# Two further groups of dummy matmuls in the attention stage of a convolution, attention and mixture-of-experts kernel on eight cores

**Trace summary.** The page is one execution under the profiler, slowest core; times in us unless marked ns, Lnnn a source line. Parts: engine busy times, 40 slices in busy tenths (PEclk is TensorE's granted clock), DMA queues, the critical chain, the costliest instruction groups (busy, mean ns, idle before and its releaser), DMA issues.

```text
span 273.9 us, 5103 instructions; the slowest of 8 cores (268.6 to 273.9 us)
## 1 busy us (share of the span) xinstructions
PE 253.3 (92%) x1685; PEld 151.4 (55%) x1685; DVE 238.3 (87%) x631; ACT 199.3 (73%) x353; POOL 62.1 (23%) x102
## 2 busy tenths in 40 slices
PE   6899999989999999888978879989998989999995
PEld 2555665555555556547712526446574656666552
DVE  1589988798999999889998997879977999999875
ACT  1168888882689989988897496969775667696662
POOL 7300000515000000015756663601151030101000
PEclk9999999999999999999999986999999999999999
DMA  6999996800000000000000000233235807174550
GB/s 162 298 317 311 326 328 225 248 6 0 1 0 2 0 1 2 1 2 0 0 2 0 2 1 0 100 140 134 105 81 188 266 2 265 20 249 120 220 225 31
DMA packets 11930, 30.00 MB, mean 110 GB/s; under 512 B 2200, under 2 KB 5504, under 8 KB 11904
## 3 DMA queue, kind: packets, MB, share of 16 engines
q1 hardware_dynamic: 11904, 29.69, 33.2%
HBM read 27.98 MB, written 1.71 MB: 108 GB/s over the span
## 4 chain that ended last, share of the span: by engine, by line
PE 54%; SPq 12%; DMA 12%; DVE 8%; ACT 7%; issue 6%; POOL 0%; DVEq 0%; ACTq 0%
PE psX L1709 10%; SPq L592 8%; DMA arena<-in_x_dram 6%; PE psX L1496 4%; DMA arena<-token_weights 3%; ACT arena L947 3%; PE psW L1496 3%; PE psF L1496 3%; DMA token_weights<-arena 3%; SPq L603 3%; PE psA L1631 3%; PE psF L1595 2%; PE psA L1496 2%; PE psA L1684 2%; PE psW L1456 2%
## 5 line engine op out<-in xcount | busy, mean ns | idle before, releaser
L1431 DVE TENSOR_TENSOR arena<-arena 128x392 f32<-128x392 f32 x64 | 34.0, 561 | 5.7 <-DMA arena<-token_weights 3.6
L1709 PE MATMUL psX<-arena,w2f 128*128 128x392 f32 x92 | 37.1, 497 | 1.3 <-DVE arena L1431 1.3
L947 ACT ACTIVATE arena<-arena,bh 128x1568 f32<-128x1568 f32 x16 | 24.6, 1599 | 1.2 <-DVE arena L559 1.2
L1496 PE MATMUL psA<-arena 128*128 128x392 f16 (+2 forms) x144 | 24.7, 325 | 0.3 <-DVE arena L1100 0.2
L1496 PE MATMUL psX<-arena 128*128 128x392 f16 (+2 forms) x144 | 24.8, 325 | 0.0
L1496 PE MATMUL psF<-arena 128*128 128x392 f16 (+2 forms) x144 | 24.7, 325 | 0.1
L1496 PE MATMUL psW<-arena 128*128 128x392 f16 (+2 forms) x144 | 24.7, 325 | 0.1
L841 ACT ACTIVATE arena<-arena 128x1568 bf16<-128x1568 int16 (+2 forms) x17 | 22.3, 1314 | 1.2 <-DVE arena L1065 0.9
L795 POOL TENSOR_TENSOR arena<-arena,neg_half 98x4 f32<-98x4 f32 x8 | 8.9, 1106 | 59.2 <-DVE arena L1369 59.2
L1017 ACT ACTIVATE arena<-psA,rwT 128x392 f32<-128x392 f32 x32 | 18.6, 582 | 4.8 <-PE psA L1686 3.2
L1017 ACT ACTIVATE arena<-psX,rwT 128x392 f32<-128x392 f32 x32 | 18.7, 585 | 3.9 <-PE psX L1686 3.2
(11 more groups left out here) (283 smaller groups left out, 612.8 us busy)
## 6 DMA issues: line engine op xcount, KB each, us to landing
arena<-in_x_dram SPq DMA_DIRECT2D x16, 784.0 KB, 17.9
arena<-token_weights SPq DMA_DIRECT2D x16, 784.0 KB, 5.5
out_dram<-arena SPq DMA_DIRECT2D x7, 196.0 KB, 6.6
arena<-in_L_conv_w_dram SPq DMA_DIRECT2D x2, 576.0 KB, 11.6
w1f<-in_L_ffn_w_dram SPq DMA_DIRECT2D x1, 512.0 KB, 14.5
w2f<-in_L_ffn_w_dram SPq DMA_DIRECT2D x1, 512.0 KB, 14.5
out_dram<-arena SPq DMA_DIRECT2D x2, 98.0 KB, 1.8
token_weights<-arena SPq DMA_DIRECT2D x8, 12.2 KB
```

Of the source, the lines that this page charges most:

```text
L947: a_.activation(v, v, ACT.Tanh, bias=bh4[:, 0:1]).then_inc(s_tanh, 1)
L1431: v_.tensor_tensor(weighed[:, v % WEIGHED_RING, :], hidden[:, v % HIDDEN_RING, :], spread[:, b % SPREAD_RING, j * HALF:(j + 1) * HALF], AL ...
L1496: ins = mm(rows_of(dst[:, b, 0:HALF])[:, r0 - b * ROWS:r1 - b * ROWS, c0:c1], cw[:, c, k * P:(k + 1) * P], signs[:, r0 + down:r1 + down, c ...
L1709: mm(acc[:, 0:HALF], w2f[:, j, :], weighed[:, v % WEIGHED_RING, :], start=False, stop=(j == EXPERTS - 1)).then_inc(s_down, 1)
```

**Timings so far.**

| | us |
|---|---|
| median of 3 runs | 276.14 (274.73 to 276.76) |
| the profiled execution's own time | 275.61 |
| its span, slowest core | 273.9 |
| its span, fastest core | 268.6 |
| TensorE busy on the slowest core | 253.3 (92% of the span) |
| VectorE busy | 238.3 (87%) |
| ScalarE busy | 199.3 (73%) |

**Task.**

```python
x = clip(batchnorm(conv3x3(sign(clip(batchnorm(conv3x3(sign(x), sign(w1))))), sign(w2)) + x), -1, 1)
t = tokens(x)                                  # 784 tokens of 128 channels an image
z = layernorm(t)
q, k = z @ Wt, z @ Wx
e = tanh(q[:, :, None] + k[:, None] + bh) @ Wa + ba     # inside a band of 32 tokens
t = t + softmax(e in the band) @ z
z = layernorm(t)
logits = z @ router_w.T                         # 8 experts, the two best are used
for e in range(8):
    out += combine[:, e] * (gelu(z @ w1[e] + b1[e]) @ w2[e] + b2[e])
t = t + out
```

**Change tried.** Eight dummy matmuls are put behind `score 1 0`, so on TensorE just ahead of `turn_probs 0 1`, and four behind `score 1 2`, just ahead of `logits 0 0`. Both groups write to `up[0]`. The earlier four groups of `keep_warm` stay as they are, in `second`.

```diff
-WARM_UP = (15, 19, 20, 8, 8, 8)
+WARM_UP = (15, 19, 20, 8, 8, 8, 8, 4)
...
-    0, score 1 0, t1_sum 0 0, tanh 1 1, t1_var 0 0, subtract_max 0 2, t1_rstd 0 0, normalise 1 3, band_max 0
+    0, score 1 0, keep_warm 0 4, t1_sum 0 0, tanh 1 1, t1_var 0 0, subtract_max 0 2, t1_rstd 0 0, normalise 1 3, band_max 0
     3, tanh 1 2, turn_probs 0 1, subtract_max 0 3, t1_normalise 0 0, score 1 1, add 1 3, turn_x2 0 0, exp 0
-    2, score 1 2, keep_probs 0 1, add 1 5, high_x2 0 0, exp 0 3, low_x2 0 0, sum 0 2, logits 0 0, residual 0
+    2, score 1 2, keep_warm 0 5, keep_probs 0 1, add 1 5, high_x2 0 0, exp 0 3, low_x2 0 0, sum 0 2, logits 0 0, residual 0
...
-                    warm_up(WARM_UP[2 + j], second, ident16[:, :], expert_rows)
+                    warm_up(WARM_UP[2 + j], second if j < 4 else up[0], ident16[:, :], expert_rows)
```

**Forecast.** The slowest core was taken to set the time, with TensorE its limit at half clock. 276.1 us less 4.4 us (5.3 us excess less 0.9 us lag) gave 271.7 us; predicted 271.5 us, range 269.8 to 275.8 us.

**Effect.** The kernel now needs 0.56% less time.

The changed kernel takes 273.6 us, median of 20 runs; the kernel before took 275.5 us, median of 20 runs beside them. The ratio is 0.9944, with a 95% interval of 0.9922 to 0.9967: faster by about 0.6%, or 1.5 us (the two medians of 20 are 1.9 us apart). The forecast was 271.5 us, with a range of 269.8 to 275.8 us. The profiled execution of the changed kernel took 273.19 us with a span of 271.4 us; before, 275.61 us with 273.9 us.

A forecast was written before the change was run, and what follows sets the result against it.

The forecast's parts named there:

- The clock: TensorE's 1.71 us idle ahead of the probability transposes: filling it keeps 2.4 GHz on every core, gaining 4.4 us.
- No delay from the added matmuls: Eight matmuls (about 1.4 us) fit into 1.71 us idle, four (about 0.7 us) against 0.64 us; delay 0 to 0.1 us.
- The size of the term: Core 1's excess over core 0 at the end, 5.3 us, less 0.9 us lag, all counted as the clock's: 4.4 us.
- a lag of 0.9 us: Core 1 was already 0.88 us later than core 0 before the clock fell; this may stay after the change.
- The strongest way to no gain: One core of eight still falling, here or at a later wait, keeps about 275.8 us; no chance of its own given.

**Why the prediction was right in its mechanism and wrong in its size.**

**The clock, right.** It was said that TensorE's idle time of 1.71 us, waiting for VectorE ahead of the second image's probability transposes, costs some cores the clock, and that eight matmuls in it prevent this. Before, the granted clock of four cores in the profile fell to 0.50, that is from 2.4 to 1.2 GHz, at about 162 us and stayed there for 6.8 us. After, it is 1.00 there on every core, and of 128 cores in 16 executions none has a mean clock of 0.990 or lower; of the kernel before it was 16 of 128. With all executions counted but those with a die at a low clock for long, it is 1 of 152 against 18 of 136, so the change makes a long fall rare and may not rule it out. With the group of eight alone it was none of 80. With the four alone the clock still fell behind the unfilled wait, on three traced cores for 3.4 us.

**No delay from the added matmuls, right.** The eight took 1.50 us of 1.71 us. The four took 0.84 us, and from the transposes to the first logits it was 3.29 us after and 3.30 us before.

**The size of the term, wrong.** The step that failed took the whole excess of a slow core over a fast one, 5.3 us, less a lag of 0.9 us that was there before the fall, for the clock's: 4.4 us. The clock was worth 2.4 us of it: a core with the fall needed 10.59 us from the transposes to the first store of token weights, one without it 8.19 us, in the trace of the kernel before as well as with the read back of the token weights cut to a quarter. The figure was there before the change: at that store core 1 was 3.28 us behind core 0, of which 0.88 us was old. With 2.4 us in place of 4.4 us the sum is 276.1 - 2.4 = 273.7 us, against 273.6 us measured, but the agreement to 0.1 us is partly luck: 276.1 us was the median of three runs, and over 20 the kernel before took 275.5 us. From there the medians differ by 1.9 us, and the ratio gives 1.5 us, less than 2.4 us, as not every execution had a long fall to save: 13 of the 16 counted had one.

**What the rest was, the main cause of the small gain.** Behind the first store the slowest core loses 2.6 to 2.9 us to the traffic of the token weights, at full clock, before the change and after it. Every core stores and reads back its token weights eight times, in two reads of 784 KB each time. Between the first and the eighth store an early core took 82.5 us and the slowest 85.3 us, both at full clock; before the change the slowest took 85.2 us. With the read back cut to a quarter all 16 traced cores took 82.1 to 82.5 us, and the slowest cores of the changed kernel fell from 271.7 us to 270.0 us in the mean. With the whole traffic, but its result unread, the later cores of the pairs were again at 271.6 us against 268.7 us. This excess needs no fall of the clock, so the warming can't bring all of it back. Some of it did go with the fall: the four cores that fell took 84.7 to 85.3 us between these stores, the later cores after the change 83.3, 83.4, 83.7 and 85.3 us. But the slowest core sets the time, and one of eight that keeps the excess is enough. It was counted as the clock's because in the profiled execution the cores that fell were also the later ones of their pairs.

That it is the two cores of a pair that hinder each other is the likely reading and not shown by a run of its own, as no run made the traffic light on one core alone. Three things speak for it. An early core reads as much as a late one and needs no more than with the light traffic (82.47 us against 82.44 us), so a core's own traffic is not enough. In all 57 pairs of the changed kernel with both cores at full clock one core ended 2.1 to 3.4 us behind the other, now the one, now the other. And what the later core loses follows its distance to the other core of its pair at the first store, in the 14 traced pairs with the whole traffic and no fall: at up to 0.4 us (four pairs) it needs 85.3 to 86.3 us from the first to the eighth store, at 0.8 to 2.1 us (ten pairs) 82.9 to 84.8 us.

The Trainium skill has the sharing on its page "HBM Reference", section "Specifications (TRN2)": the two NeuronCores of a domain share its bandwidth. The pairs of these runs agree: the mean difference between the later and the earlier core, 2.7 us, halves to 1.4 us with a quarter of the traffic.

**The strongest way to no gain.** It was that one core that still falls keeps the time near 275.8 us, a figure given without its working. In the 16 executions counted no core had a long fall; in one more a core with a mean clock of 0.986 ended at 274.8 us and the kernel took 276.5 us, so it came about once. What bounds the gain otherwise is the later core of the pairs.

**How often the fall comes.** Of 28 executions of the kernel before, 17 had at least one core with a long fall, and their slowest cores took 274.0 us in the mean; 11 had none, at 272.7 us. So the change has something to save in six of ten executions, and its ratio depends on that share. Where the kernel before fell on 5 of 96 cores it took 274.9 us, where it fell on 16 of 128, 275.6 us. Those 272.7 us are still 1 us above the changed kernel's 271.7 us. Shorter falls (a mean clock of 0.992 to 0.994 on 54 of the 224 cores, against 7 of 128) may make it up. The traces place five of these, each 3.4 us long: three behind the unfilled wait, with the four matmuls alone, where they cost 1.5 us up to the first store, and two in the kernel before with the light read back, from about 7 us on, where no added matmul stands. Which kind the 54 are is not shown.

Open, and not tried: what makes one core of a pair late before the first transfer of token weights (0 to 2.4 us at the transposes of the traced pairs that kept the clock), whether the cores of a pair begin together, and why 1.7 us of idle time costs one core the clock and not another. Core 0 of the kernel before had the same 1.70 us and kept it.

**What to carry to other kernels.**

When cores differ in clock and in time, don't price the clock by the difference of their ends: take two points that enclose the stretch at the lower clock, and compare how long the fast and the slow core need between them. Do the same for the rest of the kernel; what a late core loses there can have another cause, and some of it stays when the clock is mended. A gain on the slowest of eight cores ends at the slowest one that has nothing to gain. Here the spans couldn't show that one, as all four later cores had the fall; the 85.22 us of core 1 against the 82.65 us of core 0 behind the fall did.

**What the runs showed of the hardware that was not expected.**

- A granted clock that fell to 0.50 in the middle of the kernel stayed there for 6.8 us on all four cores of the kernel before, and for 3.4 us on the three cores that fell with the group of four alone. These long falls began 1.4 to 1.7 us after the transposes and cost 2.4 us up to the first store, the short ones began 0.6 us after them and cost 1.5 us. The short ones ended some 0.1 us before the four matmuls began, so these did not end them.
- A store of 12.2 KB took 1.4 us on core 6 of the changed kernel, whose partner (the other core of its pair) had its first store 0.4 us earlier, and 3.4 to 3.8 us on core 1 of the kernel before, 3.3 us behind its partner, which had issued its two reads of 784 KB. In the first case the read back itself took up to 8.87 us, in the second 4.42 and 4.91 us. That the partner is the reason is argued from these times, each counted from its own core's first instruction.
- The 2.4 us that a core had lost to the clock by the first store were carried through the experts almost unchanged when the traffic was light: 82.14 us between the stores with them and 82.44 us without.
- A core can be slow at full clock: with the whole read back one needed 86.28 us between the stores at a mean clock of 1.000, where its like with a quarter of the read back needed 82.44 us. The other core of its pair had its first store within 0.1 us of it; the cores 0.8 us or more behind theirs lost at most 2.4 us.
